# A fused adaLN block on one core: first head rotated by VectorE, node words made ahead of the codes, first scores gated by mask rows alone

**Trace summary.** How to read it: one execution, slowest core, us unless ns; L and a number is a source line. 1 busy time by engine, 2 the same in 40 slices (tenths; PEclk the granted TensorE clock), 3 DMA queues, 4 the chain that set the end, 5 groups by cost and what they waited for, 6 DMA issues and landing times. The chain is left out here.

```text
span 920.3 us, 21302 instructions
## 1 busy us (share of the span) xinstructions
PE 827.7 (90%) x6552; PEld 580.7 (63%) x6552; DVE 790.6 (86%) x1996; ACT 734.3 (80%) x2001; POOL 607.2 (66%) x951
## 2 busy tenths in 40 slices
PE   4459989999999999999999999999999999999893
PEld 4346656666666666666666666666666667575793
DVE  6869978998899889988998899889988888787895
ACT  6258898889888988898888888888888887865572
POOL 4556778776877677767776777677656666128492
PEclk9779999999999999999999999999999999999997
DMA  9101111121111121112121211121101110323553
GB/s 209 42 16 24 38 29 37 36 40 31 38 37 36 32 41 37 36 32 40 37 37 31 40 38 37 30 39 32 15 9 16 17 14 14 126 70 93 149 168 113
DMA packets 81039, 45.01 MB, mean 49 GB/s; under 512 B 35072, under 2 KB 79808, under 8 KB 80928
## 3 DMA queue, kind: packets, MB, share of 16 engines
q1 hardware_dynamic: 79712, 41.15, 20.3%
q0 software_dynamic: 1216, 2.51, 0.8%
HBM read 30.62 MB, written 12.43 MB: 47 GB/s over the span
## 5 line engine op out<-in xcount | busy, mean ns | idle before, releaser
L1543 PE MATMUL psum<-QK 128*128 128x128 f32 (+3 forms) x1024 | 369.8, 453 | 5.2 <-DMA wrow<-words 4.4
L768 ACT ACTIVATE probs<-psum,negmax 128x128 f32<-128x128 f32 (+3 forms) x512 | 266.8, 528 | 56.0 <-DVE negmax L1128 32.4
L530 POOL TENSOR_TENSOR R<-pcs 128x512 f32<-128x512 f32 x128 | 176.3, 1399 | 49.6 <-DVE pcs L1087 49.6
L1543 PEld LDWEIGHTS psum<-QK 128*128 128x128 f32 x1024 | 159.2, 192 | 51.0 <-issue 46.8
L556 POOL TENSOR_TENSOR coef<-rden,wslot 128x2 f32<-128x2 f32 x256 | 53.3, 208 | 173.4 <-DVE rden L1134 173.3
L1139 DVE SCALAR_TENSOR_TENSOR accs<-probs,coef,accs 128x128 f32<-128x128 f32 (+3 forms) x256 | 164.5, 643 | 2.5 <-ACT accs L777 2.5
L777 ACT ACTIVATE accs<-probs,coef 128x128 f32<-128x128 f32 (+3 forms) x256 | 148.0, 578 | 17.6 <-POOL coef L556 17.3
L1087 DVE TENSOR_TENSOR pcs<-psum,arena 128x512 f32<-128x512 f32 x256 | 161.7, 672 | 0.0
L1556 PE MATMUL psum<-ident,accs 128*128 128x128 f32 x640 | 115.9, 279 | 26.5 <-ACT QK L745 20.3
L1128 DVE CUSTOM_DVE_ANT_0 psum<-psum,outside 128x512 f32<-128x512 f32 x128 | 87.8, 700 | 51.9 <-PE psum L1545 51.2
L745 ACT ACTIVATE QK<-psum 128x384 f32<-128x384 f32 x235 | 116.1, 494 | 1.1 <-PE psum L1530 1.1
(11 more groups left out here) (272 smaller groups left out, 1558.2 us busy)
## 6 DMA issues: line engine op xcount, KB each, us to landing
weight_halves<-whl SPq DMA_DIRECT2D x48, 128.0 KB, 2.2
arena<-weight_halves SPq DMA_DIRECT2D x22, 256.0 KB, 3.1
wrow<-words SPq DMA_DIRECT2D x64, 86.0 KB
arena<-weight_halves SPq DMA_DIRECT2D x7, 512.0 KB, 6.7
wrow<-words SPq DMA_DIRECT2D x64, 42.0 KB
wst<-in_L_ffn_w_up_dram SPq DMA_DIRECT2D x14, 128.0 KB, 2.4
wst<-in_L_ffn_w_gate_dram SPq DMA_DIRECT2D x14, 128.0 KB, 2.4
wst<-in_L_ffn_w_down_dram SPq DMA_DIRECT2D x14, 128.0 KB, 2.5
```

What stands on the lines that cost most here:

```text
L530: pool.tensor_tensor(R[u][:, :, :, 0:3:2, half * HALF:(half + 1) * HALF].rearrange("p t e j f -> p (t e) j f"), halves(pc, half), halves(p ...
L768: act.activation((expB if e else expA)[:, k % (4 if e else 3), 0:w], area, ACT.Exp, scale=1.0 if k % TB < 2 else -1.0, bias=negmax[k % 4][ ...
L1543: pe.matmul(o, QK[:, u, e, rows], QK[:, u, 2, 0:w], start=True, stop=False)
```

**Timings so far.**

- median of 3 runs: 923.35 us (920.02 to 923.91)
- the profiled execution, own time: 922.07 us
- its span: 920.3 us
- TensorE busy: 827.7 us (90%)
- VectorE busy: 790.6 us (86%)
- ScalarE busy: 734.3 us (80%)
- GpSimd busy: 607.2 us (66%)

**Task.**

```python
# x (4,512,128); per head (16 heads, 4 key/value heads, 64 wide, 4 nodes):
logits = x @ wr                      # each token and head picks 2 of 4 nodes
tk_vals, tk_idx = jax.lax.top_k(logits, TOP_K)
tk_w = softmax(tk_vals)              # mixing weights of the two nodes
member = one_hot(tk_idx).sum(-2) > 0
pos = cumsum(member, axis=2) - member     # place of the token in each node
for n in range(K_NODES):
    qr = q * cos[pos_n] + rotate_half(q) * sin[pos_n]
    kr = k * cos[pos_n] + rotate_half(k) * sin[pos_n]
    scores = where(causal & member_n, qr @ kr.T * SCALE, NEG)
    outs.append(softmax(scores) @ v)
y = (tk_w * gathered outs of the two nodes).sum()
# before: h = layernorm(x)*(1+ca)+sa; after: x += ga * y @ wo,
# then a second modulated layernorm and a top-1-of-8 expert block with a shared expert
```

**Modification.** VectorE does the whole rotation of head 0 in place of GpSimd, between the products of heads 0 and 1; GpSimd starts with head 1. VectorE turns the node words before it makes the codes, and SyncE writes them to DRAM before it copies mask rows. The mask copies of the first two heads wait for 6 evictions of mask rows and not for 8, and the scores of these two heads wait for 16 counts (the masks) where they waited for 48 (masks and words). `place_outside(0)` moves from step 0 to step 1. The mixing weights' three ScalarE operations move behind the exponentials of step 0, and their VectorE product moves ahead of the angle work. The projection of head 2 moves behind step 1; `products(1, 1)` moves into step 0 and the products of head 2 into steps 1 and 2; the fifth transpose group moves from step 2 to step 3. For the later heads only the place of a wait in SyncE's list differs.

```diff
@@ -373,20 +373,22 @@
                 b, h, r = n // H, n % H, n % RING
                 sp.dma_start(mring[0:NODES, r, :, :], mk[h * NODES:(h + 1) * NODES, b, :, :]).then_inc(S[f"mm_in{r}"], 16)
-            sp.wait_ge(S["mk_ev"], 8)
+            sp.wait_ge(S["words_done"], 1)
+            for b in range(B):
+                sp.dma_start(words_d[b * H:(b + 1) * H, :], words[b * 2 * H:b * 2 * H + H, :]).then_inc(S["zero_done"], 16)
+            sp.wait_ge(S["mk_ev"], 6)
             sp.wait_ge(S["zeros_done"], 2 * RING + 1)
             for n in range(RING):
                 head_masks(n)
-            sp.wait_ge(S["words_done"], 1)
-            for b in range(B):
-                sp.dma_start(words_d[b * H:(b + 1) * H, :], words[b * 2 * H:b * 2 * H + H, :]).then_inc(S["zero_done"], 16)
             sp.wait_ge(S["zero_done"], 16 * (2 + B))
             for n in range(RING):
+                sp.wait_ge(S[f"mm_in{n}"], 16)
                 head_words(n)
+            sp.wait_ge(S["mk_ev"], 8)
             for n in range(RING, NH):
                 sp.wait_ge(S["scores_done"], 2 * TB * (n - RING + 1))
+                sp.wait_ge(S["masked"], 2 * (n - RING + 1))
                 head_masks(n)
-                sp.wait_ge(S["masked"], 2 * (n - RING + 1))
                 head_words(n)
                 i = n - RING
                 if 0 <= i - 1 < UNITS * PIECES:
@@ -552,16 +554,16 @@
             def coefficients(k):
                 n, s = k // TB, k % TB
                 a = (n // H * TB + s) * H + n % H
+                if k == 0:
+                    pool.wait_ge(S["w_done"], 2)
                 pool.wait_ge(S["rden_done"], k + 1)
                 pool.tensor_tensor(coef[k % 4][:, :], rden[k % 4][:, :], wslot[:, a, :], ALU.mult
                                    ).then_inc(S["coef_done"], 1)
             pool.wait_ge(S["codes_done"], 1)
-            for part in range(4):
-                rotate(0, part)
             rotate(1, 0)
+            pool.wait_ge(S["k_done"], 1)
             rotate(1, 1)
-            pool.wait_ge(S["w_done"], 2)
             def split(i):
                 pool.wait_ge(S["w_in"], 16 * (i + 1))
                 if i >= 1:
@@ -721,6 +723,7 @@
                                bank[(6, 1, 2, 3)[t_]][:, :].rearrange("p (h c) -> p h c", h=SPAN), ACT.Sin, scale=-TWO_PI
                                ).then_inc(S["trig_done"], 1)
             trigonometry(0)
+            act.preload_act_table(ACT.Exp)
             keep_chosen(0, 0)
             keep_positions(1)
             keep_chosen(1, 0)
@@ -728,14 +731,6 @@
             keep_chosen(0, 1)
             keep_positions(3)
             keep_chosen(1, 1)
-            act.wait_ge(S["w_step"], 3)
-            act.activation(lmax[:, 0, :], lmax[:, 0, :], ACT.Tanh, scale=0.5).then_inc(S["w_tanh"], 1)
-            act.wait_ge(S["w_tanh"], 1)
-            for e in range(2):
-                act.activation(wslot[:, :, e], lmax[:, 0, :], ACT.Identity, scale=0.5 - e, bias=one_half[:, 0:1]
-                               ).then_inc(S["w_done"], 1)
-            act.preload_act_table(ACT.Exp)
             def keep_qk(i):
                 n, tb = i // TB, i % TB
@@ -784,7 +779,16 @@
                 act.activation(yT[:, p % PAIRS, :], psM[:, :] if p < NH // 2 - 1 else bank[1][:, :], ACT.Copy
                                ).then_inc(S["y_ev"], 1)
+            def mix_weights():
+                act.wait_ge(S["w_step"], 3)
+                act.activation(lmax[:, 0, :], lmax[:, 0, :], ACT.Tanh, scale=0.5).then_inc(S["w_tanh"], 1)
+                act.wait_ge(S["w_tanh"], 1)
+                for e in range(2):
+                    act.activation(wslot[:, :, e], lmax[:, 0, :], ACT.Identity, scale=0.5 - e, bias=one_half[:, 0:1]
+                                   ).then_inc(S["w_done"], 1)
             keep_qk(0)
+            act.wait_ge(S["hs_lo"], SPLITS)
             for k in range(STEPS + 2 * TB):
                 n, s = k // TB, k % TB
                 if k + 1 < STEPS and not copies_of_vector(k + 1):
@@ -798,6 +802,8 @@
                     deviations(1, 0, LAST)
                 if k < STEPS:
                     exponentials(k)
+                if k == 0:
+                    mix_weights()
                 if tables_step(k):
                     act.preload_act_table(ACT.Sin)
                     trigonometry(n // SPAN + 1)
@@ -1029,6 +1035,8 @@
                     dve.tensor_tensor(prod[:, a0:a1, e, :], bank[4 + i][:, :].rearrange("p (a n) -> p a n", n=NODES),
                                       sel[:, a0:a1, e, :], ALU.mult).then_inc(S["pr_pos"], 1)
             dve.tensor_tensor(dif, sA, sB, ALU.subtract).then_inc(S["w_step"], 1)
+            dve.wait_ge(S["w_step"], 1)
+            dve.tensor_tensor(dif, dif, L, ALU.mult).then_inc(S["w_step"], 1)
             def angle_place(j, t_, i):
                 return trig[:, j % 2, i, :, t_, :, :].rearrange("p h s f -> p h (s f)")
@@ -1042,21 +1050,14 @@
                 y_ = over_heads(bank[(6, 1, 2, 3)[t_]])
                 dve.tensor_scalar(angle_place(0, t_, 1).bitcast(U32), y_.bitcast(U32), 0x7FFFFFFF, None, ALU.bitwise_and).then_inc(S["ang_abs"], 1)
+            dve.wait_ge(S["mk_t"], 3)
+            dve.tensor_scalar(words[:, :], bank[5][:, :], -1.0, float(WORD), ALU.mult, ALU.add).then_inc(S["words_done"], 1)
             for e, i in ((0, 0), (1, 1)):
                 dve.scalar_tensor_tensor(code[:, :, e], sel[:, :, e, i], -2.0, sel[:, :, e, i + 1], ALU.mult,
                                          ALU.subtract).then_inc(S["code_p"], 1)
             dve.wait_ge(S["code_p"], 2)
             for e, v in ((0, 0.5), (1, 1.5)):
                 dve.tensor_scalar(code[:, :, e], code[:, :, e], v, None, ALU.add).then_inc(S["code_e"], 1)
-            dve.wait_ge(S["code_e"], 2)
-            dve.tensor_tensor(lmax[:, 1, :], code[:, :, 0], code[:, :, 1], ALU.subtract).then_inc(S["gap_done"], 1)
-            dve.wait_ge(S["gap_done"], 1)
-            dve.scalar_tensor_tensor(cgap[:, :], lmax[:, 1, :], 6.0, lmax[:, 1, :], ALU.add, ALU.mult
-                                     ).then_inc(S["gap_done"], 1)
-            dve.wait_ge(S["gap_done"], 2)
-            dve.tensor_scalar(cgap[:, :], cgap[:, :], 11.0, -1.0 / 6.0, ALU.add, ALU.mult).then_inc(S["codes_done"], 1)
             rounded = over_heads(round16)
             def keep_angles(a):
@@ -1088,17 +1089,45 @@
                                       table.unsqueeze(2).to_broadcast([P, TB, 4, HALF]), ALU.mult
                                       ).then_inc(S["prod_done"], 1)
-            for e in range(2):
-                products(0, e)
-            dve.wait_ge(S["mk_t"], 3)
-            dve.tensor_scalar(words[:, :], bank[5][:, :], -1.0, float(WORD), ALU.mult, ALU.add).then_inc(S["words_done"], 1)
-            dve.wait_ge(S["w_step"], 1)
-            dve.tensor_tensor(dif, dif, L, ALU.mult).then_inc(S["w_step"], 1)
+            def first_rotation():
+                tiles = slice(0, TB)
+                def halves(t_, a):
+                    return t_.rearrange("p t e (j a f) -> p (t e) j a f", j=2, a=2)[:, :, :, a, :]
+                def over_slot(t_):
+                    return t_.unsqueeze(2).to_broadcast([P, TB, HD])
+                for e in range(2):
+                    products(0, e)
+                dve.wait_ge(S["code_e"], 2)
+                dve.tensor_tensor(lmax[:, 1, :], code[:, :, 0], code[:, :, 1], ALU.subtract).then_inc(S["gap_done"], 1)
+                dve.wait_ge(S["prod_done"], 4)
+                for half, op in ((0, ALU.subtract), (1, ALU.add)):
+                    dve.tensor_tensor(R[0][:, :, :, 0:3:2, half * HALF:(half + 1) * HALF].rearrange("p t e j f -> p (t e) j f"),
+                                      halves(pc, half), halves(ps, 1 - half), op).then_inc(S["add_done"], 1)
+                dve.wait_ge(S["gap_done"], 1)
+                dve.scalar_tensor_tensor(cgap[:, :], lmax[:, 1, :], 6.0, lmax[:, 1, :], ALU.add, ALU.mult
+                                         ).then_inc(S["gap_done"], 1)
+                dve.wait_ge(S["add_done"], 2)
+                dve.tensor_tensor(kdif[:, :, :], R[0][:, :, 0, 2, :], R[0][:, :, 1, 2, :], ALU.subtract).then_inc(S["kd_done"], 1)
+                dve.wait_ge(S["gap_done"], 2)
+                dve.tensor_scalar(cgap[:, :], cgap[:, :], 11.0, -1.0 / 6.0, ALU.add, ALU.mult).then_inc(S["codes_done"], 1)
+                dve.tensor_tensor(R[0][:, :, :, 1, :], R[0][:, :, :, 0, :], codes4[:, tiles, 0, :].unsqueeze(3).to_broadcast([P, TB, 2, HD]),
+                                  ALU.mult).then_inc(S["q_done"], 1)
+                dve.wait_ge(S["kd_done"], 1)
+                dve.wait_ge(S["codes_done"], 1)
+                dve.tensor_tensor(ktok[0][:, :, 1, :], kdif[:, :, :], over_slot(gaps3[:, tiles, 0]), ALU.mult).then_inc(S["k2_done"], 1)
+                dve.wait_ge(S["k2_done"], 1)
```

(28 more changed lines are left out.)

**After the run.** Run time stayed within half a per cent, down by 0.27%.

| | before | changed |
|---|---|---|
| median | 921.32 us (20 runs, 919.77 to 923.91) | 918.68 us (20 runs, 917.24 to 922.84) |
| ratio, 95% interval | | 0.9973 (0.9963 to 0.9982) |
| the profiled execution, own time | 922.07 us | 918.83 us |
| its span | 920.3 us | 917.1 us |
| VectorE busy | 790.6 us | 792.9 us |

The changed kernel is 0.27% faster, 2.6 us between the medians. The three runs known at first put the kernel before at 923.35 us; more runs of it put it at 921.32.

What follows compares the result with a forecast made beforehand. VectorE, full in the loop, bounds the kernel, so the end moves with its loop start: 7.0 us earlier, less 1.3 and 2.0, nets 3.7 us; a high median before adds a little, giving 919.0 us, range 915.5 to 922.6.

Steps and rivals of the forecast that it cites:

- the full engine of the loop: Loop: VectorE is busy 11.97 of 12 us, so the end moves with its loop start plus any work added to it.
- what then gates the first scores: Opening: with the words' round trip off the path, head 0's rotation decides when scores start, near 58.3 us.
- VectorE's rotation: Opening, head 0: nine VectorE operations, an estimated 4.7 us, ending near 56.8 with the word conversion ahead.
- The masks: Opening: copied some 5 us earlier than 56.41, so they are there when head 0's rotation ends.
- Transposes and copy: Opening, between head 0's rotation and the first scores: they add 1.5 us, so scores start near 58.3.
- a forecast of 59.8 and 7.0: Loop start: first row maximum near 59.8 us where it was 66.77, 7.0 us earlier.
- a pair of products moved into the loop: First loop steps: VectorE's added work gives back 1.3 us of the lead.
- The second term: First loop steps: first coefficients, behind head 1's rotation on GpSimd, come near 67.5, not 70.59, holding VectorE back another 2 us.
- the sum of 3.7: Whole kernel: net gain of 7.0 - 1.3 - 2.0 = 3.7 us.
- that median lying high: Starting time: the median before lies near the top of its runs (920.02 to 923.91), which adds a little to the gain.
- The side risk: Fifth step waits for head 1's rotation, started 2 us later; all gain lost and some 2 us more: 925 us; slower 0.08.

**Why the prediction was near, and where its sum was off.**

Times with a plus are counted from the start of VectorE's products for head 0, which opens the work on the first head. The loop has four steps for each head, each begins on VectorE with a row maximum, and the third head's first one is the place at which the lead has become constant.

**The main cause.** In the kernel before, the first scores wait 4.37 us for the node words to come back from DRAM, although only the last step of a head uses them. Without that wait the loop starts earlier and keeps a part of its lead. Shown by a run: the kernel before, with only the scores' wait reduced to the mask rows and the first use of the words moved one step back, has the third head's first row maximum at +35.32. The kernel before has it at +38.73 and the whole change at +35.52. So the loosened wait on its own gives 3.41 us, and all parts of the change together 3.21, or 3.41 too when counted from the angle work ahead of head 0's products, where the two lists differ by 0.20 us. The words can be taken off the path in another way as well: with the old wait put back into the changed kernel, where the words are made ahead of the codes, the scores started 0.08 us later after the transposes and from the first row maximum on nothing changed (25.18 us to the third head's for 25.15).

**What bounds, and the first 7 us.** The prediction took VectorE for the full engine of the loop and the end for moving with the loop's start. That held: the lead is the same from the sixth step on. It took the rotation of head 0 for what then gates the first scores. That step failed. VectorE's rotation was estimated at nine operations, 4.7 us and a finish near 56.8; it is ten operations, 4.34 us and a finish at 56.34. But TensorE starts the transposes only at 57.74, 1.40 us after the keys are ready, since its list has mask-row and position work ahead of them and the transposes then wait for a copy of ScalarE. The masks were copied 3.30 us earlier and not some 5, which held nothing up. Transposes and copy took 1.13 us and not 1.5, and the row maximum came 1.10 us behind the scores' start and not 1.5. So the first row maximum at 59.97, 6.80 us earlier (7.15 from head 0's products) for a forecast of 59.8 and 7.0, is near by errors that offset each other.

**VectorE for GpSimd.** A 512-column addition of two operands takes 0.68 us on VectorE and 1.27 on GpSimd in these traces. The Trainium skill, "Trainium Architecture — The Big Picture", section "The five engines, in one table", calls GpSimd 2 times slower than VectorE at streaming elementwise work; the trace agrees, with 1.27 against 0.68. But the faster rotation is not kept. The change has its first row maximum 3.22 us ahead of the kernel with the loosened wait alone (+10.37 against +13.59), and at the third head nothing of it remains (+35.52 against +35.32). From one to the other VectorE is busy for 1.37 us more in the change (21.79 against 20.42), for a pair of products that moved into the loop, and idle for 2.05 us more (3.36 against 1.31).

**The term that was off.** The prediction gave back 1.3 us for a pair of products moved into the loop and 2.0 us for the first coefficients, which come behind head 1's rotation in GpSimd's list: 3.3 us. Measured, against the kernel before and from the first row maximum to the third head's: 3.94 us, of which 1.36 us are more work of VectorE (21.79 us busy; 20.61 with the pair put back ahead of the loop), so this term was right, and 2.58 us are more idle time of VectorE. The second term was too small and named the wrong link. The first coefficients are not the link: with them computed 4.1 us earlier, the third head came at +35.51 and not +35.52. The second coefficients are one. The timeline of ScalarE in the changed kernel shows both waits, and the longer one is the harmless one:

```profile
68.68 0.40 ACT L772 ACTIVATE accs<-probs,coef 128x128 f32<-128x128 f32 x1 [4.53 <-POOL coef L560]
...
72.62 0.51 ACT L772 ACTIVATE accs<-probs,coef 128x256 f32<-128x256 f32 x1 [2.04 <-POOL coef L560]
```

The chain reads: VectorE waits 1.34 us, until 64.37, for head 1's first rotation part. It reaches the second half of head 2's products only at 68.51. GpSimd's part that consumes them runs from 69.87, and the second coefficients stand behind it, at 72.40. ScalarE then still owes the exponentials of step 3 before it copies step 5's operands at 74.36, and the scores of step 5 start at 74.89. With only these coefficients moved ahead of that rotation part, step 5's scores started 1.71 us earlier and the third head 0.61 us earlier (+34.91 for +35.52). So this link is shown to bind, for 0.61 of the 2.58 us. VectorE's whole idle time of 3.36 us in the change is, by its timeline, 1.34 us for head 1's first rotation part, 0.76 for the scores of step 4, 0.62 for the exponentials of step 3, 0.57 for the scores of step 5 and small gaps. No run took all of it back, so what sets the rest is read from the timeline and not shown.

**The clock.** TensorE's granted clock is 0.50 (1.2 GHz, the lower of its two levels) from 70 to 73 us in the changed kernel, after it had idled 1.73 us for head 1's keys and 0.59 for products. The Trainium skill, "TensorE: Matmul & The Clock Gate", section "What's actually happening", says that the throttled state is the default and activity releases it; the trace agrees, as eight added matmuls in that idle time kept the clock at 1.00 from 68 to 76 us. It did not matter here: the third head came at +35.54 with the clock held and at +35.52 without. It seems to have mattered in one place. With the last products of head 1 put back ahead of the loop, step 5's scores started 1.39 us sooner after the first row maximum. But TensorE had idled 2.98 us, ran them at the lower level (the granted clock was 0.57 from 72 to 76 us), and needed 2.82 us from their start to the row maximum and not 1.57. From the first row maximum to the third head's that kernel took 25.00 us and the change 25.15, so that almost nothing was won. This reading rests on one trace; holding the clock in that kernel was not tried.

**The total.** The forecast of 919.0 us came close to the 918.68 measured, but it set out from 923.35 us, a median of three runs, took the sum of 3.7 off and 0.65 more for that median lying high. Twenty runs put the kernel before at 921.32. The forecast gain of 3.7 us by the sum, and 4.35 against that median, compares with 3.2 us between the two profiled spans and 2.6 us between the medians. The right total owes something to luck: a start that was 2 us too high and a gain that was 1 to 2 us too large. The side risk, that head 1's later rotation would take back all and 2 us more, did not come true; the waits behind that rotation took at most 2.58 of the 7.15 us.

**What stays open.** The kernel with the first coefficients moved has nearly the same trace as the change up to the third head, and yet its timed ratio is 0.9997 (0.9983 to 1.0012) against 0.9973 (0.9963 to 0.9982). Its trace loses 1.2 us more near 130 us, where TensorE's clock had fallen in a stall around the second set of sine tables. Three of the eight traces have this loss. Whether it happens more often in some kernels than in others was not settled.

**What to carry to other kernels.**

A wait on several things should be cut down to what its own consumer reads: here the loosened count of one wait was worth as much as a re-planned opening, 3.4 us against 3.2. When work moves off an engine to start a loop sooner, follow that engine's list through the first few rounds: the next item waits behind the moved one's successor, and the lead at the first row is not the lead that lasts (7.15 us became 3.21). The longest wait is not for that reason the one to cut: a wait of 4.53 us was free, and one of 2.04 us in the next step was not. When an experiment is counted from a common start, look at where its delay first shows: 0.74 of 0.82 us stood ahead of the wait that was put back, and so were not its price.

**What the runs showed of the hardware.**

The lead over the kernel before is constant to 0.02 us from step 6 to step 30, so behind the first row maximum a single trace resolves shifts of a tenth of a microsecond where twelve timed executions resolve about one. Ahead of it a trace does not: the same opening reached head 0's transposes between 8.14 and 8.90 us after head 0's products.

The same instructions run in two versions near 120 to 130 us, where TensorE waits for new sine tables. The windows view of the change with its row of VectorE, and then those of the kernel with the first coefficients moved:

```profile
120.00:126.00 6.00, 2.70 (x11) 1.35 (x11) 4.10 (x9) 5.82 (x19) 2.86 (x6) 1.00 0.09 25
...
130.01 0.70 DVE L1157 CUSTOM_DVE_ANT_0 psum<-psum,outside 128x512 f32<-128x512 f32 x1 [1.87 <-PE psum L1575]
```

```profile
120.00:126.00 6.00, 3.82 (x8) 1.81 (x9) 3.73 (x9) 5.82 (x18) 2.84 (x6) 0.64 0.06 19
...
131.59 0.70 DVE L1158 CUSTOM_DVE_ANT_0 psum<-psum,outside 128x512 f32<-128x512 f32 x1 [3.08 <-PE psum L1576]
```

With a granted clock of 0.64 there, VectorE waited 3.08 us for the scores of the step behind it, with 1.00 it waited 1.87: 1.2 us, in one execution and not in the other. In the eight traces it waited 3.01 to 3.08 us in three, whose clock was 0.66 to 0.70 from 120 to 130 us, and 1.87 or 1.88 us in five. Four of the five had the clock at 1.00. The fifth, the kernel before, had it at 0.83 and lost nothing, so a fall of the clock there does not always cost. The start of head 0's products, between 47.77 and 49.99 us, also goes with the clock: in the changed kernel it was still 0.50 at 40 to 42 us (products at 49.60), and it was 1.00 there in the kernel with the last products of head 1 ahead of the loop (products at 48.06).
